# Zeros unpacked in five pieces over turns 3 to 7, and another order in turns 0 to 2, in a quantized gated FFN on eight cores

### Which function is being tuned?

```python
y = x @ W.T + b + 2.0 * ((x @ A[slot]) @ B[slot])       # D = 512, rank 16
w = scale[g] * (q - (zero[g] + 1))                      # unpacked from uint32, F = 1376
gate, up = y @ w_gu[:, :F], y @ w_gu[:, F:]
out = x + (silu(gate) * up) @ w_d
```

### What does the change do?

The zeros of the gate and up weights come in five pieces and those of the down weights in three, each of one tile width; the later ones are unpacked in turns 3 to 7 where before two larger pieces stood in turns 3 and 4. ScalarE makes all passes of the down banks in down turns 0 to 5, before in 1 and 2. In turn 2 the products of turn 1's groups 2 and 3 stand ahead of those of turn 2's groups 0 and 1. In turn 0 VectorE makes the first up pass ahead of two of its splits of y, ScalarE makes the second up pass, and the first sum of down weights moves forward; GpSimd makes the weights of turn 3 behind the split of turn 0. The general form, which does not run here, is written shorter.

```diff
@@ -44,8 +44,8 @@
 BIAS = -16.0
 
 EARLY, PREPARED = 3, 3
-ZEROS_OF = [range(0, 3), range(3, 7), range(7, 11)]
-DOWN_ZEROS_OF = [range(0, 4), range(4, 10)]
+ZEROS_OF = [range(0, 3), range(3, 7), range(7, 9), range(9, 10), range(10, 11)]
+DOWN_ZEROS_OF = [range(0, 4), range(4, 7), range(7, 10)]
 GU_SLOTS, D_SLOTS, SUM_SLOTS, H_SLOTS = 6, 6, 3, 4
 
 
@@ -83,7 +83,7 @@
 FIRST_HALF, SECOND_HALF = (0, 3), (1, 2)
 OUT_ORDER = FIRST_HALF + SECOND_HALF
 LAST_BANK = OUT_ORDER[-1]
-SCALAR_ONLY = (1, 2)
+SCALAR_ONLY = range(0, 6)
 
 
 def group_of(m):
@@ -285,6 +285,9 @@
             load_q_d(1, range(EARLY, FT - 1))
             load_z_d(1)
             load_z_gu(2)
+            load_z_gu(3)
+            load_z_d(2)
+            load_z_gu(4)
             load_q_gu(2, range(2 * EARLY, FT))
             load_q_d_tail()
             for i, j in enumerate(OUT_ORDER):
@@ -355,7 +358,11 @@
                                        h_hi[0:n, m % H_SLOTS].bitcast(F32), ALU.subtract).then_inc(h_lo_made, 1)
 
                 if is_regular:
-                    for m in range(1, FT):
+                    down_weights(0)
+                    h_high(0)
+                    h_low(0)
+                    gate_up_weights(3)
+                    for m in range(2, FT):
                         if m + 2 < FT:
                             gate_up_weights(m + 2)
                         down_weights(m - 1)
@@ -423,6 +432,12 @@
                     act.activation(gu_ps[0:n, bank, :], gu_ps[0:n, bank, :], ACT.Copy,
                                    scale=r_gu[0:n, m, 0, g:g + 1]).then_inc(gu_passed[bank], 1)
 
+                def pass_first_up():
+                    bank = gu_bank(0, 1)
+                    act.wait_ge(gu_filled[bank], 2)
+                    act.activation(gu_ps[:, bank, :], gu_ps[:, bank, :], ACT.Copy, scale=r_gu[:, 0, 1, 1:2]
+                                   ).then_inc(gu_passed[bank], 1)
+
                 def silu(m):
                     n, bank = width(m), gu_bank(m, 0)
                     act.wait_ge(gu_filled[bank], gu_turn(m, GU_GROUPS))
@@ -441,13 +456,19 @@
                 if is_regular:
                     act.wait_ge(ratios_made, 2)
                     for m in range(FT):
+                        if m == 2:
+                            pass_gate(m - 1, 2)
                         pass_gate(m, 0)
                         if m == 0:
                             y_high(KT - 1)
-                        if m >= 1:
+                        if m >= 1 and m != 2:
                             pass_gate(m - 1, 2)
+                        if m == 2:
+                            silu(m - 1)
                         pass_gate(m, 1)
-                        if m >= 1:
+                        if m == 0:
+                            pass_first_up()
+                        if m >= 1 and m != 2:
                             silu(m - 1)
                         if 3 <= m < FT - 1:
                             for j in SECOND_HALF:
@@ -554,15 +576,10 @@
                         zw_d[:, ms].rearrange("p m (j c) -> p (m j) c", c=TILE_WORDS))
 
             def prepare_gate_up_zeros(i):
-
                 dve.wait_ge(z_gu_loaded[i], 16)
                 flip(zw_gu[:, zeros_words(ZEROS_OF[i])])
-                full = range(ZEROS_OF[i].start, min(ZEROS_OF[i].stop, FT - 1))
-                unpack_low(*gate_up_zeros(full))
-                if full != ZEROS_OF[i]:
-                    unpack_low(*gate_up_zeros(range(FT - 1, FT)))
-                    unpack_high(*gate_up_zeros(range(FT - 1, FT)))
-                settle(unpack_high(*gate_up_zeros(full)))
+                unpack_low(*gate_up_zeros(ZEROS_OF[i]))
+                settle(unpack_high(*gate_up_zeros(ZEROS_OF[i])))
 
             def prepare_down_zeros(i):
                 dve.wait_ge(z_d_loaded[i], 16)
@@ -660,20 +677,28 @@
                     dve.tensor_scalar(down_ps[:, j, :], down_ps[:, j, :], r_d[:, j, m:m + 1], None,
                                       ALU.mult).then_inc(down_passed[j], 1)
 
-                for j in range(KT - 1):
-                    y_low(j)
+                y_low(0)
+                y_low(1)
                 if is_regular:
-                    for m in range(FT):
-                        pass_up(m, 0)
-                        if m == 0:
-                            y_low(KT - 1)
-                        if m >= 1:
+                    pass_up(0, 0)
+                    y_low(2)
+                    y_low(3)
+                    sum_down(0)
+                    for m in range(1, FT):
+                        if m == 2:
                             pass_up(m - 1, 2)
-                        pass_up(m, 1)
-                        if PREPARED <= m + 2 < FT:
+                            pass_up(m, 0)
+                            inner(m - 1)
+                            pass_up(m, 1)
                             sum_gate_up(m + 2)
-                        if m >= 1:
+                        else:
+                            pass_up(m, 0)
+                            pass_up(m - 1, 2)
+                            pass_up(m, 1)
+                            if m + 2 < FT:
+                                sum_gate_up(m + 2)
                             inner(m - 1)
+                        if m >= 2:
                             sum_down(m - 1)
                         if 2 <= m < FT - 1 and m - 2 not in SCALAR_ONLY:
                             pass_down(m - 2, 3)
@@ -681,6 +706,12 @@
                             prepare_down_zeros(1)
                         if m == 4:
                             prepare_gate_up_zeros(2)
+                        if m == 5:
+                            prepare_gate_up_zeros(3)
+                        if m == 6:
+                            prepare_down_zeros(2)
+                        if m == 7:
+                            prepare_gate_up_zeros(4)
                     pass_up(FT - 1, 2)
                     sum_down(FT - 1)
                     m = FT - 1
@@ -698,37 +729,45 @@
                 else:
-                    y_low(KT - 1)
-                    dve.wait_ge(z_gu_loaded[2], 16)
-                    dve.wait_ge(z_d_loaded[1], 16)
+                    y_low(2)
+                    y_low(3)
+                    for loaded in z_gu_loaded + z_d_loaded:
+                        dve.wait_ge(loaded, 16)
...
@@ -868,14 +906,20 @@
 
                 if is_regular:
                     for m in range(FT):
-                        gate_up(m, 0)
-                        if m == 0:
-                            adapters_up(KT - 1)
-                        if m >= 1:
+                        if m == 2:
                             gate_up(m - 1, 2)
-                        gate_up(m, 1)
-                        if m >= 1:
+                            gate_up(m, 0)
                             gate_up(m - 1, 3)
+                            gate_up(m, 1)
+                        else:
+                            gate_up(m, 0)
+                            if m == 0:
+                                adapters_up(KT - 1)
+                            else:
+                                gate_up(m - 1, 2)
+                            gate_up(m, 1)
+                            if m >= 1:
+                                gate_up(m - 1, 3)
                         if 3 <= m < FT - 1:
                             down(m - 3, SECOND_HALF)
                         if 2 <= m < FT - 1:
```

More of the change, by code:

```diff
@@ L141, in adaln_ffn @@
         group_rows = sb("group_rows", [P, N_GROUPS], U32)
-        scale_rows = sb("scale_rows", [P, KT], U32)
+        scale_rows = sb("scale_rows", [P, FT, KT], U32)
         odd = sb("odd", [P, 1])
@@ L172, in adaln_ffn @@
         b_loaded = sem("b_loaded")
-        z_gu_loaded = [sem(f"z_gu_loaded{i}") for i in range(3)]
-        z_d_loaded = [sem(f"z_d_loaded{i}") for i in range(2)]
+        z_gu_loaded = [sem(f"z_gu_loaded{i}") for i in range(len(ZEROS_OF))]
+        z_d_loaded = [sem(f"z_d_loaded{i}") for i in range(len(DOWN_ZEROS_OF))]
         q_gu_loaded = [sem(f"q_gu_loaded{i}") for i in range(3)]
@@ L370, in form @@
                         gather(zw_d[:, m, :], z_d_rows, group_rows[:, KT + m:KT + m + 1], zeros_gathered)
+                    pool.wait_ge(scale_rows_made, 1)
                     for m in range(FT):
-                        pool.wait_ge(scale_rows_made, m + 1)
+                        if m >= 1:
+                            pool.wait_ge(general_done, m)
                         for k in range(KT):
-                            gather(general_s[:, k * 2 * P:(k + 1) * 2 * P], s_gu_rows, scale_rows[:, k:k + 1],
+                            gather(general_s[:, k * 2 * P:(k + 1) * 2 * P], s_gu_rows, scale_rows[:, m, k:k + 1],
                                    scales_gathered)
@@ L545, in gate_up_zeros, with general_gate_up_zeros @@
                         zw_gu[:, words].rearrange("p (t c) -> p t c", c=of))
-            def general_gate_up_zeros(g, of, words):
```

(32 more changed lines are left out.)

### What did one profiled run look like?

How to read it: one execution, slowest core, us unless ns; L and a number is a source line. 1 busy time by engine, 2 the same in 40 slices (tenths; PEclk the granted TensorE clock), 3 DMA queues, 4 the chain that set the end, 5 groups by cost and what they waited for, 6 DMA issues and landing times.

```text
span 99.6 us, 1207 instructions; the slowest of 8 cores (97.3 to 99.6 us)
## 1 busy us (share of the span) xinstructions
PE 86.0 (86%) x354; PEld 66.1 (66%) x354; DVE 76.3 (77%) x144; ACT 57.0 (57%) x90; POOL 43.8 (44%) x54
## 2 busy tenths in 40 slices
PE   0059999999999899999899799999999999999700
PEld 0047788788878567778586578878878877768400
DVE  0250997699388899999999998999989878795910
ACT  0542624200577646759779487877869687786000
POOL 1177051160400076766737449474755727093000
PEclk9999999999999999999999999999999999999995
DMA  2899999398970000000000000000000000000370
GB/s 53 210 209 317 327 280 275 106 196 210 261 158 0 3 0 0 0 0 0 0 3 0 0 7 0 0 0 0 0 0 3 0 7 0 0 0 0 139 272 16
DMA packets 4280, 7.60 MB, mean 76 GB/s; under 512 B 848, under 2 KB 1840, under 8 KB 4272
## 3 DMA queue, kind: packets, MB, share of 16 engines
q1 hardware_dynamic: 3088, 5.35, 19.9%
q10 hardware_dynamic: 864, 1.12, 4.2%
q0 software_dynamic: 320, 1.05, 3.5%
HBM read 6.46 MB, written 1.05 MB: 75 GB/s over the span
## 4 chain that ended last, share of the span: by engine, by line
PE 68%; DVE 17%; issue 5%; ACTq 3%; ACT 3%; DVEq 0%
PE psum L836 17%; PE psum L839 15%; PE psum L772 14%; PE psum L853 7%; PE psum L861 7%; PE psum L814 4%; PE psum L805 4%; DVE h_in L654 3%; DVE x_in L698 3%; DVE psum L645 2%; ACTq L390 2%; DVE q_d_sb L582 2%; DVE q_gu_sb L576 2%; ACT L392 1%; DVE z_gu_sb L534 1%
## 5 line engine op out<-in xcount | busy, mean ns | idle before, releaser
L836 PE MATMUL psum<-y_hi,gu_w 128*128 128x512 f32 (+1 forms) x88 | 36.1, 410 | 1.8 <-DVE psum L645 1.1
L839 PE MATMUL psum<-y_lo,gu_w 128*128 128x512 f32 (+1 forms) x88 | 34.6, 394 | 0.0
L645 DVE TENSOR_SCALAR psum<-psum,ratios 128x512 f32<-128x512 f32 (+1 forms) x33 | 24.7, 757 | 3.3 <-PE psum L839 3.2
L423 ACT ACTIVATE psum<-psum,ratios 128x512 f32<-128x512 f32 (+1 forms) x33 | 21.7, 663 | 7.4 <-PE psum L839 7.2
L322 POOL TENSOR_SCALAR gu_w<-gu_sum 128x1024 fp32r<-128x1024 uint8 (+1 forms) x11 | 11.4, 1034 | 26.2 <-DVE gu_sum L592 26.2
L836 PEld LDWEIGHTS psum<-y_hi,gu_w 128*128 128x128 f32 (+1 forms) x88 | 16.3, 185 | 9.3 <-DVE psum L645 3.3
L436 ACT ACTIVATE psum<-psum,ratios 128x512 f32<-128x512 f32 x30 | 18.2, 660 | 2.6 <-PE psum L861 2.6
L839 PEld LDWEIGHTS psum<-y_lo,gu_w 128*128 128x128 f32 (+1 forms) x88 | 16.4, 186 | 3.5
L853 PE MATMUL psum<-x_hi,d_w 128*128 128x512 f32 (+1 forms) x44 | 17.3, 397 | 0.0
L861 PE MATMUL psum<-x_lo,d_w 128*128 128x512 f32 (+1 forms) x44 | 17.2, 396 | 0.0
L354 POOL TENSOR_TENSOR x_lo<-h_in,x_hi 128x512 fp32r<-128x512 f32 x10 | 13.1, 1311 | 0.8
(11 more groups left out here) (56 smaller groups left out, 86.7 us busy)
## 6 DMA issues: line engine op xcount, KB each, us to landing
x_in<-xT SPq DMA_DIRECT2D x4, 256.0 KB, 2.6
wc_in<-wcT ACTq DMA_DIRECT2D x4, 256.0 KB, 7.9
outT<-x_in SPq DMA_DIRECT2D x4, 256.0 KB, 2.5
q_gu_sb<-q_gu SPq DMA_DIRECT2D x4, 192.0 KB, 8.4
q_gu_sb<-q_gu SPq DMA_DIRECT2D x2, 304.0 KB, 6.9
q_d_sb<-q_d SPq DMA_DIRECT2D x2, 224.0 KB, 5.0
zw_gu<-z_gu SPq DMA_DIRECT2D x1, 256.0 KB, 12.3
zw_gu<-z_gu SPq DMA_DIRECT2D x1, 240.0 KB, 6.2
```

The source lines that it names most:

```text
L423: act.activation(gu_ps[0:n, bank, :], gu_ps[0:n, bank, :], ACT.Copy, scale=r_gu[0:n, m, 0, g:g + 1]).then_inc(gu_passed[bank], 1)
L645: dve.tensor_scalar(gu_ps[0:n, bank, :], gu_ps[0:n, bank, :], r_gu[0:n, m, 1, g:g + 1], None, ALU.mult).then_inc(gu_passed[bank], 1)
L836: pe.matmul(out, w, y_hi[:, g, :], start=(g == 0), stop=False, skip_group_check=(g > 0))
L839: pe.matmul(out, w, y_lo[:, g, :], start=False, stop=True, skip_group_check=(g > 0)).then_inc(gu_filled[bank], 1)
```

### What were the times without the change?

| what | value |
|---|---|
| time, median of 3 runs | 102.03 us (101.71 to 102.36) |
| the profiled execution: time, span of the slowest core | 101.42 us, 99.6 us |
| spans of the eight cores | 97.3 to 99.6 us |
| busy share PE, DVE, ACT, POOL | 86%, 77%, 57%, 44% |
| chain that ended last: PE, DVE, ACT | 68%, 17%, 3% |
| DVE busy in 40:48, 48:56 | 7.70, 7.66 of 8.00 us |
| ACT busy in the same | 6.23, 6.00 of 8.00 us |
| granted TensorE clock of the slowest core | 0.989 |

### What happened to the run time?

New time over old: 0.975, so faster.

The changed kernel takes 99.59 us (median, 99.45 to 100.27) where the kernel before, run beside it, takes 102.19. The ratio is 0.975 with a 95% interval of 0.971 to 0.979: 2.6 us less, give or take 0.45. The profiled execution took 99.63 us with a span of 97.8 us on its slowest core.

The account below looks back on a forecast made before the run. TensorE was taken to bound the loop, with only its waits to win: 0.57 + 0.3 + 0.53 + 0.89 = 2.3 us, plus perhaps 0.3 from turn 0, so 102.03 - 2.6 = 99.4 us, range 98.4 to 101.0.

Parts of the forecast that it names:

- Turn 0, priced at 0.3 us: The earlier up pass of turn 0 gives perhaps 0.3 us on TensorE's chain.
- The wait for the gate: TensorE, 33.88 to 34.68: turn 2's first product waits for turn 0's gate, 0.57 us over pitch; turn 1's third group covers it.
- The estimate of 0.3: TensorE's next wait after the gate's, for the inner product on VectorE, costs some 0.3 us more.
- The waits behind the zeros: TensorE before 49.00 and at 54.53 to 55.65 waits for VectorE's pass, late behind the zeros; 0.53 and 0.89 us lost.
- the passes moved to ScalarE pay for the pieces: VectorE drops one output bank's pass in the turns with zeros in pieces of 96 to 256 words, which pays for them.
- ScalarE just holds, with eight operations in a turn: ScalarE takes over the pass; eight operations of 0.6 to 0.7 us fill about 5.2 of 5.6 us.
- The way to slower: ScalarE does not hold, four further turns wait 0.6 us each, GpSimd's weights come late: 102.8 us; chance of slower 0.04.
- GpSimd's weights of turn 3: Now behind turn 0's split on GpSimd, they arrive 1 us late in the strongest slower case.

### Why was the prediction right?

The prediction gave 99.4 us, 2.6 us less than before, with a range of 98.4 to 101.0; measured were 99.59 us beside 102.19. It held that TensorE bounds the loop and that the change can win only TensorE's waits in turns 0 to 5. Here the loop is the time from TensorE's first gate product to its last down product, a turn is the work on one of the 11 tiles, a pass is the multiplication of a bank of sums by a ratio of scales, and a piece is what VectorE unpacks of the zeros at one time.

**The main cause.** The loop on TensorE is 2.12 us shorter (66.20 to 64.08), because products that had waited for VectorE and for one gate on ScalarE no longer do, or wait less. In a second comparison the changed kernel was 2.2 us faster (ratio 0.979, 0.973 to 0.985), as the loop has it. Two parts of the change make the gain, and they were run apart: the new order of turns 0 to 2 alone shortens the loop by 0.56 us, the small pieces of zeros together with the passes moved to ScalarE shorten it by 1.51, and the two sum to 2.07 of the 2.12.

**The sum.** The four terms of the forecast, 0.3, 0.87, 0.53 and 0.89 us, measured 0.24, 1.10, 0.26 and 0.89, and 0.40 us that the sum did not have is lost in turns 3 and 6 to 8. So the mechanism held and the sizes did so in part; that the first comparison shows just the 2.6 us of the forecast, where the loop gave 2.1, is partly luck.

**Turn 0, priced at 0.3 us.** VectorE makes the first up pass ahead of two splits of y; turn 0 went from 3.15 to 2.91, 0.24 us. The steps of 0.38 and 0.34 us to the seventh and eighth gate or up product of the kernel before, which wait for that pass, became 0.23 each. Right.

**The wait for the gate, priced at 0.87 us (0.57 and an estimate of 0.3).** With turn 1's third group put ahead of turn 2's first, turns 1 and 2 are 1.10 us shorter. The estimate of 0.3 was too small, as TensorE's rows in the kernel before show, right behind the wait of 0.57 before the product at 34.68:

```profile
34.99 0.39 PE L839 MATMUL psum<-y_lo,gu_w 128*128 128x512 f32 x1
35.58 0.50 PE L836 MATMUL psum<-y_hi,gu_w 128*128 128x512 f32 x1 [0.20 <-DVE h_in L654]
35.92 0.39 PE L839 MATMUL psum<-y_lo,gu_w 128*128 128x512 f32 x1
```

The second wait loses 0.36 us over the pitch of 0.23, and the steps behind the two waits (0.31 and 0.34) lose 0.19 more. But the gain is not all kept: TensorE comes earlier to turn 3, VectorE does not. With the old zeros and passes turn 3 became 0.78 us longer, and the order alone earned 0.56 of the 1.33 us that turns 0 to 2 gave. In the changed kernel turn 3 takes 6.14 us where the same kernel with the old order has 5.69. The prediction took the covered wait as all gain; that step was too simple, and the excess over its size (1.10 for 0.87) hid part of it. Turn 3 in the end is only 0.11 us longer than before, since the pass taken off VectorE in turn 2 gives most of the 0.78 back; the sum had neither.

**The waits behind the zeros, priced at 0.53 and 0.89 us.** Turn 5 gained 0.89 us, exactly its term. Turn 4 gained 0.26 in place of 0.53, as the lateness of VectorE from turn 2 reaches into it: with the old order turn 4 gains 0.57, and with the new order but no zeros unpacked in turns 3 to 7 it takes 5.65 us, so late VectorE and piece together cost it.

**That the passes moved to ScalarE pay for the pieces.** This held more strictly than the prediction said, but not in all the turns that it named: in turns 3 and 4 ScalarE made all four passes before the change too, so what the move pays for are the pieces of turns 5 to 7 and the room in turn 2. With the new order in place, the loop is 65.64 us with neither, 65.63 with the passes moved and two large pieces, 66.44 with small pieces and the passes kept, and 64.08 with both. The moved passes alone gain nothing and the small pieces alone cost 0.80 us; together they gain 1.56. A piece takes VectorE 1.0 to 1.2 us and the pass 0.7, and a turn has room for one of them: with both on VectorE every turn from 6 to 8 takes 6.3 to 6.4 us, with the piece alone 5.7. The pass taken off turn 2 is worth as much (turn 3 takes 6.80 us with it on VectorE and 6.14 without).

**That ScalarE just holds, with eight operations in a turn.** Nearly: turns 6 to 8 take 5.66 to 5.69 us where they took 5.57, 0.29 us in all, which the sum did not have. With the zeros of turns 3 to 7 not unpacked at all these turns still take 5.65, and between 45 and 74 us TensorE's weight loads wait five times for ScalarE in either kernel (twice before the change), so this is the eighth operation, the fourth down pass, and not the zeros. ScalarE is not full: in turn 5 of the changed kernel it idles 0.37, 0.24 and 0.24 us (ahead of 54.80, 55.74 and 59.53). The gate pass stands behind four down passes, which is the likelier cause; no run changed that order. The way to slower, a whole extra pass of 0.6 us in each such turn, did not come about; the cost is 0.1 us a turn.

**GpSimd's weights of turn 3, which the prediction's way to slower had 1 us late.** Timeline of GpSimd in the changed kernel:

```profile
37.74 1.05 POOL L325 TENSOR_SCALAR gu_w<-gu_sum 128x1024 fp32r<-128x1024 uint8 x1
```

They are done at 38.79; the first product that uses them starts at 39.01, without a wait, 0.22 us later. There is no more room than that.

**What stays open.** The comparison in which the prediction was measured shows 2.6 us, the loop 2.1. The interval covers the difference, but it does not say how far two kernels with the same loop differ. How far device times scatter beyond the loop is seen from the new order alone and from the changed kernel with two large pieces: their loops are equal (65.64 and 65.63), they do the same work ahead of it, and on one chip their ratios to the kernel before are 0.989 (0.986 to 0.991) and 0.998 (0.996 to 1.000), 0.9 us apart. Among the cores of one execution the loop of the kernel before starts at 26.50 to 27.93 us and what follows the start of its last down product takes 4.61 to 6.14 us, and the slowest core sets the time. Why both spread so was not tried. That the shorter general form or the other order of the loads changes the time is not shown by any run, and not run by itself. The run of the new order alone holds the moves in turn 0 and GpSimd's new order too; they are told apart only by the turns in which the gains lie.

### What carries over to other kernels?

On an engine that is nearly full, moving work away and cutting work into pieces can need each other, as here: a piece that is cut small enough still needs a turn with room for it, and room alone does not help a piece that is larger than it. A covered wait of the bounding engine is a gain only if the engine behind the next wait also comes earlier, so after pulling work forward, look at the next turn's first wait and at who is late there. Take the length of each turn from the starts of the products on all cores: where the device times of two kernels with equal loops lay 0.9 us apart, this table agreed to a tenth of a microsecond among the cores and showed which turn paid.

### What did the runs show of the hardware?

From 96 to 256 words the pieces cost VectorE almost the same whatever their size: from the start of the flip to the next pass, 96 words took 1.03 us (68.69 to 69.72) and 256 words 1.17 (51.59 to 52.76). (The 480 words of the kernel with two large pieces took 2.06, 52.34 to 54.40.) In each piece one of three like instructions takes some 0.6 us and the others 0.2 to 0.3. VectorE and GpSimd in the changed kernel, two timelines:

```profile
40.02 1.03 DVE L617 TENSOR_TENSOR d_sum<-q_d_sb,z_d_sb 128x256 uint16<-128x256 uint16 x1
...
45.90 0.25 DVE L552 TENSOR_SCALAR zw_d<-zw_d 128x192 uint32<-128x192 uint32 x1
46.19 0.61 DVE L555 TENSOR_SCALAR z_d_sb<-zw_d 128x192 uint32<-128x192 uint32 x1
46.72 0.24 DVE L558 TENSOR_SCALAR z_d_sb<-zw_d 128x192 uint32<-128x192 uint32 x1
```

```profile
39.88 1.05 POOL L325 TENSOR_SCALAR gu_w<-gu_sum 128x1024 fp32r<-128x1024 uint8 x1 [1.09 <-DVE gu_sum L609]
...
46.07 0.62 POOL L333 TENSOR_SCALAR d_w<-d_sum 128x512 fp32r<-128x512 uint8 x1 [0.49 <-DVE d_sum L617]
```

The long instructions shown begin while GpSimd works and end 0.11 to 0.12 us after it: 41.05 behind 40.93, 46.80 behind 46.69; in the other four pieces the long one ends 0.07 to 0.14 us after it. The sum of L617 that takes 1.03 us here takes 0.29 in all other turns but the last (0.72). The Trainium skill, "SBUF — State Buffer", section "Who interferes with whom", says that a VectorE instruction with two SBUF inputs, or in a two-port mode, and a GpSimd instruction that reads SBUF hold a common port by turns, and that the one that comes second is blocked until the first is done. By that rule the sum waits for GpSimd's weights, and the trace agrees: it ends 0.12 us after them.

In the kernel with the small pieces and the moved passes but the old order, the sum of that turn comes when those weights are done (41.38 behind 41.27) and takes 0.29 us; there the unpacking ahead of it, 0.28 us in the changed kernel, takes 0.64. VectorE and GpSimd in that kernel:

```profile
40.71 0.64 DVE L580 TENSOR_SCALAR q_d_sb<-q_d_sb,ints_sb 128x128 uint32<-128x128 uint32 x1
41.38 0.29 DVE L598 TENSOR_TENSOR d_sum<-q_d_sb,z_d_sb 128x256 uint16<-128x256 uint16 x1
```

```profile
40.22 1.05 POOL L325 TENSOR_SCALAR gu_w<-gu_sum 128x1024 fp32r<-128x1024 uint8 x1 [0.70 <-DVE gu_sum L590]
```

In the changed kernel the long sum stands right ahead of the pass for which turn 3 waits. That its extra 0.74 us makes turn 3 late is argued from this place: more than the 0.43 us that the wait at 41.78 costs (a step of 0.66 over the pitch of 0.23), but no run moved the sum alone.
